# Causal masking of transposed attention scores: a mask matmul on TensorE or an affine selection on GpSimd

### What is the reference?

```python
def _L1_attn_ref(x, Wq, Wk, Wv):
    q = jnp.einsum('btc,hc->bth', x, Wq)
    k = jnp.einsum('btc,hc->bth', x, Wk)
    v = jnp.einsum('btc,hc->bth', x, Wv)
    scores = jnp.einsum('bth,bsh->bts', q, k) * Cd ** (-0.5)
    causal = jnp.tril(jnp.ones((Td, Td), dtype=bool))
    scores = jnp.where(causal, scores, -jnp.inf)
    attn = jax.nn.softmax(scores, axis=-1)
    return jnp.einsum('bts,bsh->bth', attn, v)
...
t = t + _L1_attn_ref(_ln_t(t), L1_attn_Wq, L1_attn_Wk, L1_attn_Wv)
```

### What does the change do?

The mask matmul of the transposed scores goes. In its place GpSimd, once both exponentials of a diagonal unit are there, sets the later keys in the first 128 columns of each of the unit's two tiles to zero, in `EX32` and in `EHI`: four affine selections in place per unit, and a semaphore for which VectorE's subtraction of that unit waits. The call stands first in GpSimd's slot. The mask of `top_scores` stays as it is.

```diff
+        def diagonal(u):
+
+            b, g, j = units[u]
+            return j >= 2 * g
+
+        masked_no = {u: n for n, u in enumerate(u for u in range(len(units)) if diagonal(u))}
...
-                mm = pe.matmul(o, kl[:, ks], qh[:, qs], start=False, stop=k < 4 * g)
-                if k >= 4 * g:
-                    mm = pe.matmul(o[:, 0:128], mask16, ident16, start=False, stop=True)
+                mm = pe.matmul(o, kl[:, ks], qh[:, qs], start=False, stop=True)
...
+            def drop_later_keys(u):
+
+                pool.wait_ge(sem("hi_ev"), u + 1)
+                for k, q, at, w in key_tiles(u):
+                    for x in (EX32[u % 2], EHI[u % 3]):
+                        ins = pool.affine_select(x[:, at:at + 128], x[:, at:at + 128], [[1, 128]], ALU.is_ge, 0.0, base=0, channel_multiplier=-1)
+                ins.then_inc(sem("masked"), 1)
+
             for s in slots:
+                if s - 1 in masked_no:
+                    drop_later_keys(s - 1)
...
                 dve.wait_ge(sem("hi_ev"), u + 1)
+                if u in masked_no:
+                    dve.wait_ge(sem("masked"), masked_no[u] + 1)
```

### What does the profiler show before the change?

The page is one execution under the profiler, slowest core; times in us unless marked ns, Lnnn a source line. Parts: engine busy times, 40 slices in busy tenths (PEclk is TensorE's granted clock), DMA queues, the critical chain, the costliest instruction groups (busy, mean ns, idle before and its releaser), DMA issues.

```text
span 1833.3 us, 29104 instructions
## 1 busy us (share of the span) xinstructions
PE 1611.7 (88%) x10763; PEld 947.9 (52%) x10763; DVE 1462.3 (80%) x2597; ACT 988.4 (54%) x1465; POOL 637.8 (35%) x712
## 2 busy tenths in 40 slices
PE   7676878898999894799999999999999999999684
PEld 6541222298899894344444544445444454445342
DVE  6789878867676689798878998789988798875872
ACT  6314111134454354577777666777666776677520
POOL 7654866702290073235820320002560012000633
PEclk9787989998999997799999999999999999999896
DMA  8093465270000061000110120001122021001892
GB/s 213 24 270 115 111 163 150 72 207 1 2 1 1 1 191 4 1 1 1 36 46 1 27 43 13 12 1 24 30 75 58 1 81 47 1 12 59 298 379 80
DMA packets 148937, 130.75 MB, mean 71 GB/s; under 512 B 39168, under 2 KB 124864, under 8 KB 147232
## 3 DMA queue, kind: packets, MB, share of 16 engines
q1 hardware_dynamic: 145280, 116.39, 22.6%
q10 hardware_dynamic: 1536, 9.35, 1.4%
q0 software_dynamic: 1984, 3.16, 0.5%
HBM read 92.38 MB, written 30.27 MB: 67 GB/s over the span
## 4 chain that ended last, share of the span: by engine, by line
PE 69%; DVE 18%; ACT 6%; issue 5%; DMA 2%; POOL 1%; ACTq 0%; POOLq 0%; SPq 0%; DVEq 0%
PE PS L565 6%; PE PS L567 5%; PE PS L566 5%; PE PS L586 5%; PE PS L587 5%; PE PS L588 5%; PE PS L1731 5%; PE PS L1588 5%; PE PS L1597 4%; PE PS L547 4%; PE PS L1515 3%; ACT Z L833 2%; DVE U L1339 2%; DVE U L1260 2%; PE PS L535 2%
## 5 line engine op out<-in xcount | busy, mean ns | idle before, releaser
L830 ACT ACTIVATE Z<-PS,MI 128x1024 f32<-128x1024 f32 (+2 forms) x288 | 300.3, 1043 | 250.5 <-PE PS L567 221.1
L1037 DVE TENSOR_TENSOR DB<-Z 128x1024 f16<-128x1024 f32 (+2 forms) x288 | 333.6, 1158 | 100.4 <-ACT Z L833 50.8
L1017 DVE TENSOR_REDUCE MI<-PS 128x1 f32<-128x512 f32 (+2 forms) x576 | 356.3, 639 | 36.9 <-PE PS L547 20.1
L833 ACT ACTIVATE Z<-PS,MI 128x1024 f16<-128x1024 f32 (+2 forms) x288 | 298.5, 1037 | 0.0
L760 POOL TENSOR_SCALAR Z<-U,Z 128x128 f32<-128x128 f32 x104 | 66.9, 657 | 338.6 <-PE PS L588 236.4
L743 POOL TENSOR_SCALAR U<-U,Z 128x128 f32<-128x128 f32 x128 | 72.0, 589 | 322.6 <-DVE MI L1067 322.6
L1260 DVE TENSOR_TENSOR U<-A,PS 128x1408 f32<-128x1408 f32 x99 | 154.1, 1615 | 28.9 <-PE PS L1725 28.6
L1272 POOL TENSOR_TENSOR U<-A,U 128x1408 f32<-128x1408 f32 x45 | 142.3, 3191 | 70.0 <-PE PS L1731 51.0
L1731 PE MATMUL PS<-U 128*32 128x352 f32 x1152 | 115.9, 507 | 21.9 <-DVE Z L2107 21.9
L586 PE MATMUL PS<-Z,A 128*128 128x512 f16 (+3 forms) x288 | 104.5, 363 | 6.2 <-ACT CST L841 6.2
L586 PE MATMUL PS<-Z,V 128*128 128x512 f16 (+3 forms) x288 | 104.0, 361 | 4.0 <-ACT CST L841 4.0
(11 more groups left out here) (455 smaller groups left out, 3454.7 us busy)
## 6 DMA issues: line engine op xcount, KB each, us to landing
V<-in_L_ffn_weight SPq DMA_DIRECT2D x16, 1024.0 KB, 11.2
U<-in_L_ffn_weight SPq DMA_DIRECT2D x14, 1024.0 KB, 15.5
A<-x_planes SPq DMA_DIRECT2D x24, 528.0 KB, 9.7
U<-in_x SPq DMA_DIRECT2D x16, 512.0 KB, 4.9
V<-in_x SPq DMA_DIRECT2D x4, 2048.0 KB, 32.7
mixed<-V ACTq DMA_DIRECT2D x8, 1024.0 KB, 4.3
U<-mixed SPq DMA_DIRECT2D x16, 512.0 KB, 5.3
Z<-in_x SPq DMA_DIRECT2D x16, 512.0 KB, 4.6
```

The source lines that it names most:

```text
L830: act.activation(EX32[u % 2][:, 0:w], s, ACT.Exp, scale=SCALE / (QUP * KUP), bias=pb).then_inc(sem("ex_ev"), 1)
L833: act.activation(EHI[u % 3][:, 0:w], s, ACT.Exp, scale=SCALE / (QUP * KUP), bias=pb).then_inc(sem("hi_ev"), 1)
L1017: dve.tensor_reduce(bm[:, g % 2, t, k:k + 1], PS[:, 4 + chunk_no[c] % 2, 0:w], AX.X, ALU.max).then_inc(sem("ch_ev"), 1)
L1037: dve.tensor_tensor(ELO[u % 3][:, 0:w], EX32[u % 2][:, 0:w], EHI[u % 3][:, 0:w], ALU.subtract).then_inc(sem("lo_ev"), 1)
```

### What were the times without the change?

| what | value |
| --- | --- |
| time, median of 3 | 1833.54 us (1833.42 to 1836.74) |
| span of the profiled execution | 1833.3 us |
| PE busy | 1611.7 us (88%), 10763 matmuls |
| DVE busy | 1462.3 us (80%) |
| ACT busy | 988.4 us (54%) |
| POOL busy | 637.8 us (35%) |
| chain that ended last | PE 69%, DVE 18%, ACT 6% |
| first to last masking matmul of the transposed scores | 759.8 to 1683.2 us |

### What was predicted before the run?

TensorE was taken to set the attention stage's pace, VectorE close behind. 29 us of new waits less 6.4 us for removed matmuls made about +22 us; it predicted 1854 us, range 1827 to 1888.

### Did it help?

Run time went up by 2.0%.

The changed kernel takes 1871.13 us (1868.89 to 1872.35) beside 1834.93 us of the kernel before: a ratio of 1.0202, 95% interval 1.0184 to 1.0220, or 36 us more. The span of the profiled execution is 1867.1 us (1833.3 before).

What follows compares the result with a forecast made beforehand.

Steps and rivals of the forecast that it cites:

- Its own sum: Attention stage: 32 x 0.9 = 29 us of new TensorE waits, less 6.4 us gained, about +22 us.
- The mechanism: Diagonal units: VectorE, in order, waits about 2.2 us for selections; the maximum behind slips, so TensorE waits for its bank.
- the weighing would survive: TensorE's weighing of the 896-wide diagonal unit lies 2.71 us behind the subtraction's end, so the stall does not delay it.
- a group's second, 384-wide unit adds little: Second diagonal unit of each group: it finds VectorE late anyway, so its selections add little waiting.
- The price of a selection: GpSimd, each 128x128 selection: 0.55 to 0.65 us, so 2.2 to 2.6 us for a diagonal unit's four.
- The loss per group, 0.9 us: TensorE waits about 0.9 us for the maximum's bank in each of 32 query groups, 29 us in sum.
- a stall of 2.2 us: VectorE stands still about 2.2 us before the 896-wide diagonal unit's subtraction, waiting for GpSimd's four selections.
- a slack of 1.25 us: From the maximum's reduction end at 1303.05 to TensorE's chunk at 1304.30, which needs its bank: 1.25 us.
- The prediction's own way to the other side: Selections of 0.3 us or less, a 1.2 us stall within the slack: 1828 us; faster by over 0.2% had chance 0.19.
- The term that was named but not priced: Where GpSimd is still busy with a normalization, or VectorE can't catch up, the loss is more; no size given.
- The gain of 6.4 us: TensorE, attention stage: one matmul fewer in each of 128 diagonal tiles, 128 x 0.05 = 6.4 us, nearly all on the path.
- the 0.05 predicted: Each removed mask matmul holds TensorE only for the distance between two starts, 0.05 us.

### Why was the prediction right, and where its steps were not?

The main cause of the 36 us: GpSimd's selections stand between ScalarE's exponential and VectorE's subtraction, VectorE works in order, and the maxima for which TensorE waits stand behind that subtraction. With the first maximum and the job's finish taken ahead of the subtraction, and nothing else altered, the kernel took 1838.1 us instead of 1871.1, and TensorE's wait for the maxima's banks fell from 43.4 to 17.3 us (14.7 in the kernel before, over the same window). How large the loss is, is set by how late the selections come: with GpSimd's image and token-row work kept out of the way of a group's two diagonal units, and VectorE's order as in the change, it took 1851.5 us, and with both orders 1833.8, a ratio of 1.0004 (0.9994 to 1.0013) to the kernel before. The two causes overlap: VectorE's order alone gives back 33 us of the 36, GpSimd's alone 19.6, since a late selection costs most where maxima stand behind it. The kernel before was not run with the maxima ahead of the subtraction, so what that order is worth without selections is not shown; the wait for the maxima's banks is no shorter with it than before.

The prediction of 1854 us, slower, in a range of 1827 to 1888, had the direction right and the measured time inside its range. Its own sum, 32 x 0.9 us less 6.4 us on 1833.5 us, gives 1856 us. Step by step:

- **The mechanism was right.** It said that VectorE's in-order wait would push back the maximum and that TensorE would wait for that maximum's bank, while the weighing would survive. In the changed kernel TensorE's wait for the banks grows by 28.7 us, and it waits once, for 1.4 us, on a late subtraction. That a group's second, 384-wide unit adds little fits too: 7.2 of VectorE's 57.5 us of waiting are there.
- **The price of a selection was too high.** It took 0.55 to 0.65 us from the nearest row, the mean of 0.657 us of a tensor-scalar of that shape, whose median is 0.451 us: a few long ones lift the mean. Measured: means of 0.393 us in fp32 and 0.299 in fp16, with a median of 0.294 us over both, and 1.03 to 1.9 us for a unit's four, 1.05 in the median, instead of 2.2 to 2.6. The Trainium skill, "GPSIMD Engine Reference", section "3.1 Elementwise — side-by-side cycle accounting", gives 1.8 cycles of 1.2 GHz per element as the best case of a tight loop; for 128 elements that makes an estimate of 0.19 us, and the measured means lie above it, at 1.6 and 2 times that.
- **The loss per group, 0.9 us, was almost four times too high in a quiet group, one in which GpSimd has nothing else to do.** The sum took 0.9 us of waiting in each of 32 groups, 29 us, from a stall of 2.2 us and a slack of 1.25 us. In the very group that was read, VectorE stands still for 1.16 us, and TensorE's chunk of untransposed scores that needs the maximum's bank starts 0.23 us late. The stall was too long, by the price of the selections, and the slack too large: it reached to the chunk's start, while the weight load ahead of the chunk comes 0.12 us behind the reduction's end, and the removed matmuls bring TensorE there sooner. The prediction's own way to the other side, selections of 0.3 us and a stall of 1.2 us that fits the slack, was nearer to what such groups do. The second and third batch grow by only 2.8 and 2.2 us, and in both the growth lies in the first, narrow groups.
- **The term that was named but not priced carried more than half.** That it is more where GpSimd is still busy got no number. In the changed kernel four groups of the first batch and one of the fourth find GpSimd at image, token or row work; their subtractions start up to 6.6 us after the exponential's end, and clearing GpSimd's way gave back 19.6 us. That the forecast came within 17 us is thus owed to two errors against each other.
- **The gain of 6.4 us did not show in the time.** With the mask matmul put back beside the selections the kernel took 1871.0 us, as without it. The price per matmul fits all the same: with the first maximum taken ahead of the subtraction, the second and third batch, where GpSimd is quiet, gain 3.7 us over 32 units, 0.057 us for each of the 64 matmuls if all of it is theirs, beside the 0.05 predicted. In the changed kernel TensorE reaches the wait for the maximum's bank sooner without them, and there loses what they gave: in the quiet group the chunk starts 0.45 us behind the matmul ahead of it, with the mask matmuls put back 0.33, and with the maximum first 0.21, as before the change. A matmul taken out counts only where TensorE is not waiting for something else shortly after.
- **The clock was not foreseen.** Behind the long waits TensorE ran at the lower level: counted in the timelines from the first unit's second exponential on, 40 matmuls of 512 columns took over 0.5 us, beside 7 before. They start 0.43 us apart instead of 0.22, so the 33 more cost about 33 x 0.21 = 7 us, by an estimate from these rows. With GpSimd's way cleared there are 7 of them, with the maximum first 6.

Open is, with the maximum first and GpSimd's way cleared, why the removed matmuls do not show in the whole time. In that run's one trace the last three batches gain 5.4 us, the first grows by 3.2, and behind the last unit 2.4 us are lost again. Of the 3.2 us, 1.8 come right behind the second group, in whose slots images are not yet held: the selections of its second unit start 2.7 us behind the exponential, and the subtraction 4.7 us. Another 2.2 us come between the diagonal units of later groups, in a batch that shares GpSimd and VectorE with images; no run tells what causes these, nor what the end of the kernel loses.

### To carry to other kernels

A short step moved to an idle engine is priced by where it stands in two orders: behind what it queues on its new engine, and ahead of what in the order of the engine that waits for it. Before such a move, look at the groups in which the new engine is busy, not at a quiet one, and put work that others wait for ahead of the new wait. An instruction saved on the engine that sets the pace is worth nothing where that engine then waits anyway.

### What was not expected of the hardware?

An affine selection in place on 128x128 took less time on GpSimd than a tensor-scalar of that shape: 0.393 us (fp32) and 0.299 us (fp16) beside 0.642 us in the mean, and a median of 0.294 beside 0.450 us, in the same run. TensorE can lose time where the list shows no wait: a chunk that a reduction released started 0.45 us behind the matmul ahead of it instead of 0.21, with 0.07 us between the end that is printed for that matmul and its own start. A wait of TensorE of 3.04 us brought 3.3 us at a granted clock of 0.50 behind it, so that a long wait costs more than its length.
